# Gathers without a bounds check, one pair of edge banks, and x and bias added on VectorE in a graph network kernel

## The chip, the cores and the metric

The kernel runs on one core of one Trainium2 chip. The metric is the device time of one execution in microseconds, the median of several runs. The engines are named as in the profile: PE is TensorE, DVE is VectorE, ACT is ScalarE, POOL is GpSimd, SP is SyncE.

## The reference

There are 6250 nodes with 256 features, and 106250 edges (50000 in both directions and a loop for each node), sorted by their destination, with 64 features each. What is computed, cut to what matters:

```python
xn = layernorm(x)
# gnn: one message per edge, summed per destination
msgs = silu(concat([xn[src], edge_attr], -1) @ W + b)
agg  = segment_sum(msgs, dst, 6250)
gnn  = (agg - mean(agg)) * rsqrt(var(agg) + 1e-3) * gamma + beta
# mix: linear attention, 8 heads of 64, keys and values normalized per head
q, k, v = split(xn @ Wqkv.T);  k, v = norm(k), norm(v)
mix  = (q @ (k.T @ v) / 6250) @ Wout.T + bout
x    = x + gnn + mix
# ffn: each node goes to one of 32 experts
xf   = layernorm(x)
e    = argmax(xf @ router_w.T + router_b)
x    = x + relu(relu(xf @ W1[e] + b1[e]) @ W2[e] + b2[e])
```

## The kernel before

The nodes lie in 49 tiles of 128 rows. The work goes through three stages.

The first normalizes x, turns it and multiplies it with the node part of W; the product `y_dram` and the turned rows `xt_dram` are stored in HBM. The second, the edge stage, is the long one. Its edges are cut into 210 chunks of four groups of 128 edges (three chunks are a supertile, the last three chunks hold one group each). For each chunk POOL issues an indirect DMA per group, which fetches the rows of `y_dram` that the source indices name into `msg`, a ring of ten chunks (`gather`, L632 to L642). PE multiplies the edge features with the edge part of W into PSUM banks (`edge_products`, L690), VectorE adds the product to the gathered rows (`add_products`, L868), ScalarE applies Silu in place (L1137), and PE sums the messages into windows of 32 destinations (`segment_sums`, L715), which it then places (L724) and VectorE adds to `acc` (L888). A gather waits until the segment sums of ten chunks earlier are done.

Each engine has its own program, written out in this order by hand: one Python loop over n from 0 to 209 on PE, VectorE, ScalarE and SP, and each iteration has the chunk's own steps and some of other work. Two kinds of other work share this loop. In iterations 4 to 101 there are 98 key and value units: `keys_values(u)` multiplies into bank 6 (L739), ScalarE copies it out (L1152), squares and roots follow, VectorE scales the values (L907), and `dots` (L747) multiplies values with keys. From iteration 120 on there are the node batches, 15 of three tiles and one of four, one batch in six chunks; `batch_at(n, k)` says which batch has its step with offset k in iteration n. A batch loads `mix_xt` and `x_rows` (`c_load`, L275); PE sums bias, x and the mix product in PSUM (`c_mix`, L283 to L295); VectorE takes the statistics of the aggregate, centres it (L385), and adds it and the sum in PSUM (`c_sum`, L398); it takes statistics again, makes the normalized rows `xf` (`c_norm`, L410); PE turns them (`c_turn`, L305), ScalarE copies them, and PE and VectorE choose the expert and count ranks (`c_logits`, `c_choose`, `c_count`, `c_ranks`). In between, iterations 114 to 119 check on VectorE that no edge fell outside its window (`find_missed`, L958).

The PSUM banks in the edge stage: 0 to 3 edge products, a pair for even and a pair for odd chunks; 4 and 5 windows; 6 and 7 keys, values and dots, later the node batches.

The third stage scatters all node rows to slots ordered by expert (L1682), runs the experts over the slots and scatters the results (L1523). Its gathers and scatters keep their bounds check in both kernels.

Of the kernel before, what the change touches and what calls it, by code (L numbers as in the profile page):

```python
# [24 lines left out]
ALU = mybir.AluOpType  # L25
# [6 lines left out]
P = 128  # L32
# [57 lines left out]
def program(nc, x, attr, src, dst, base_group, base_row, w_gnn, b_gnn, gamma, beta, wq, wk_t, wv_t,  # L90
            wout_t, bout, router_t, router_b, experts, out):
    with ExitStack() as ctx:
# [78 lines left out]
        dve_tick = sem("dve_tick")  # L171
        pe_tick = sem("pe_tick")
        pool_tick = sem("pool_tick")
# [32 lines left out]
        class Buffers:  # L206
# [15 lines left out]
            bias = sb("bias", [2 * WINDOW, D], F32R)  # L222
            bias_rows = sb("bias_rows", [2 * WINDOW, P], F32R)
            bias_row = sb("bias_row", [2 * WINDOW, 2])
# [8 lines left out]
        class Semaphores:  # L233
            def __init__(self, tag):
                self.nodes_landed = sem(f"nodes_landed_{tag}")
                self.mix_summed = sem(f"mix_summed_{tag}")
                self.mix_read = sem(f"mix_read_{tag}")
# [14 lines left out]
                self.rank_kept = sem(f"rank_kept_{tag}")  # L252
# [5 lines left out]
        def region(j, m):  # L258
            if m == C_LAST:
                return banks[:, j:j + 1, 0:D]  # L260
            return banks[:, 6:7, j * D:(j + 1) * D] if j < 2 else banks[:, 7:8, 0:D]

        def turned_region(j, m):

            if m == C_LAST:
                return banks[:, j:j + 1, 0:D]
            return banks[:, 6:7, j % 2 * D:(j % 2 + 1) * D]
# [7 lines left out]
        def c_load(sp, S, n, m=CB, first=False):  # L275
            if not first:

                sp.wait_ge(S.mix_summed, n * 2)
            tiles = bass.ds(n * CB, m)
            sp.dma_start(c_buf.mix_xt[:, 0:m, :], xt_tiles[:, tiles, :]).then_inc(S.nodes_landed, 16)  # L280
            sp.dma_start(c_buf.x_rows[:, 0:m, :], x_tiles[:, tiles, :]).then_inc(S.nodes_landed, 16)

        def c_mix(pe, S, n, part, m=CB, first=False):  # L283

            if part == 0:
                pe.wait_ge(S.nodes_landed, n * 32 + 32)
                if not first:

                    pe.wait_ge(S.copied, n * 2)
            for j in part_of(part, m):  # L290
# [6 lines left out]
            ins.then_inc(S.mix_summed, 1)  # L297

        def c_turn(pe, S, n, part, m=CB):
            pe.wait_ge(S.xf_made, n + 1)  # L300
            if part == 1:
                pe.wait_ge(S.copied, n * 2 + 1)
            for j in part_of(part, m):
                for k in range(KC):
                    ins = pe.transpose(flat(turned_region(j, m))[:, k * P:(k + 1) * P], c_buf.xf[:, j, k * P:(k + 1) * P], ident[:, :])  # L305
            ins.then_inc(S.turned, 1)

        def c_logits(pe, S, n, m=CB, first=False):
            pe.wait_ge(S.copied, n * 2 + 2)
            if not first:  # L310
                pe.wait_ge(S.ranks_read, n)

            pe.matmul(banks[:, 7, 0:m * EXPERTS], ones[0:1, :], rb_rows[0:1, None, :].to_broadcast([1, m, EXPERTS]), start=True, stop=True)
            for j in range(m):
                for k in range(KC):
                    ins = pe.matmul(banks[:, 7, j * EXPERTS:(j + 1) * EXPERTS], c_buf.xf_t[:, j, k * P:(k + 1) * P], router[:, k, :],
# [3 lines left out]
        def c_count(pe, S, n, m=CB, first=False):  # L320
# [5 lines left out]
            else:  # L326
                pe.wait_ge(S.batch_added, n)
            pe.matmul(banks[:, 7, 0:m * EXPERTS], c_buf.ones[:, :], c_buf.counted[:, None, :].to_broadcast([P, m, EXPERTS]), start=True, stop=True)
# [23 lines left out]
        def c_moments(dve, S, n, which, m=CB, first=False):  # L352

            if which == 1:
                dve.wait_ge(S.mix_read, n * 2 + 2)
            dve.sem_inc(dve_tick, 1)
# [8 lines left out]
            dve.sem_inc(dve_tick, 1)  # L365
# [24 lines left out]
        def c_sum(dve, S, n, part, m=CB):  # L390

            if part == 0:
                c_invert(dve, S, n, 0, m)
                dve.wait_ge(S.centred, n + 1)
            dve.wait_ge(S.mix_summed, n * 2 + part + 1)
            for j in part_of(part, m):
# [3 lines left out]
            ins.then_inc(S.mix_read, 1)  # L400

# [12 lines left out]
        def c_choose(dve, S, n, m=CB, first=False):  # L414
# [3 lines left out]
            logits = banks[:, 7, 0:m * EXPERTS].rearrange("p (j e) -> p j e", j=m)  # L418
# [14 lines left out]
        def c_ranks(dve, S, n, m=CB):  # L433
# [8 lines left out]
            dve.tensor_reduce(rank[:, bass.ds(n * CB, m)], c_buf.own_rank[:, 0:m, :], AX.X, ALU.add).then_inc(S.rank_kept, 1)  # L442
# [4 lines left out]
        def c_pe(pe, S, n, m=CB, first=False):  # L447
            for part in range(2):
                if part == 1 and not first:
                    pe.wait_ge(S.ranks_read, n)  # L450
                c_mix(pe, S, n, part, m, first)
            pe.wait_ge(S.mix_read, n * 2 + 2)
            for part in range(2):
                c_turn(pe, S, n, part, m)
# [9 lines left out]
        def c_dve(dve, S, n, m=CB, first=False):  # L464
            c_moments(dve, S, n, 0, m, first)
            c_centre(dve, S, n, m)
            for part in range(2):
                c_sum(dve, S, n, part, m)
# [6 lines left out]
        with ExitStack() as ctx_b:  # L475
# [80 lines left out]
            with nc.Block() as block:  # L556
# [5 lines left out]
                def _(sp):  # L562
# [48 lines left out]
                    for n in range(NC):  # L611
# [11 lines left out]
                        if n == FIND_MISSED:  # L623
                            c_load(sp, S, 0, first=True)
                        b = batch_at(n, 5)
                        if b is not None:
                            c_load(sp, S, b + 1, CB if b + 1 < CN - 1 else C_LAST)
# [3 lines left out]
                def _(pool):  # L631
                    def gather(n):  # L632
# [7 lines left out]
                        for g in range(GROUPS if n < NC - QUADS else LAST_GROUPS):  # L640
                            pool.indirect_dma_start(  # L641
                                msg[:, c, g, :], None, y_dram,  # L642
                                bass.IndirectOffsetOnAxis(ap=src_i[:, n * GROUPS + g:n * GROUPS + g + 1], axis=0),
                                bounds_check=N_NODES - 1, oob_is_err=False).then_inc(gathered[c], 16)
# [44 lines left out]
                def _(pe):  # L689
                    def edge_products(n):  # L690
# [37 lines left out]
                    def keys_values(u):  # L728
# [6 lines left out]
                        else:  # L735
# [61 lines left out]
                    for n in range(NC):  # L797
# [16 lines left out]
                        if n == FIND_MISSED + STEPS:  # L814
                            pe.wait_ge(c_ready, 1)
                            pe.wait_ge(w_mix_made, 1)
                            pe.matmul(banks[:, 7, P:P + 1], ones[:, :], miss_sum[:, 0:1], start=True, stop=True).then_inc(miss_found, 1)
                        b = batch_at(n, 10)
                        if b is not None:
                            if b + 1 < CN - 1:  # L820
                                pe.wait_ge(S.mix_read, (b + 2) * 2)
                            c_logits(pe, S, b, first=(b == 0))
                        b = batch_at(n, 12)
                        if b is not None:
                            c_count(pe, S, b, first=(b == 0))
                        for part in range(2):
                            b = batch_at(n, 6 + part)
                            if b is not None:
                                c_turn(pe, S, b, part)
                        b = batch_at(n, 2)  # L830
                        if b is not None:
                            c_mix(pe, S, b, 0, first=(b == 0))
                        b = batch_at(n, 3)
                        if b is not None:
                            if b == 0:
                                pe.wait_ge(miss_known, 1)
                            if b >= 2:
                                pe.wait_ge(S.ranks_read, b - 1)
                            c_mix(pe, S, b, 1, first=(b == 0))
# [3 lines left out]
                    c_count(pe, S, b - 1)  # L843
                    c_turn(pe, S, b, 0)
                    place_windows(NS - 1)
                    c_turn(pe, S, b, 1)
# [977 lines left out]
```

## Time and profile before

| | |
|---|---|
| median of 3 runs | 1422.39 us (1420.58 to 1423.19) |
| profiled execution, its own time | 1422.76 us |
| its span | 1421.0 us |
| PE busy | 1018.6 us (72%), granted clock 0.863 |
| VectorE busy | 739.9 us (52%) |
| ScalarE busy | 687.1 us (48%) |
| POOL busy | 966.4 us (68%) |

The span runs from the first to the last instruction of the profiled execution. The busy time of an engine is the time in which at least one of its instructions ran.
### The profile page before, as it was taken

To read this page: it belongs to the slowest core of one execution; us is meant where nothing else is said; L and a number is where in the kernel's file an instruction comes from. 1 tells how busy PE (TensorE), PEld (TensorE's weight loads), DVE (VectorE), ACT (ScalarE), POOL (GpSimd) and SP (SyncE) were. 2 spreads that over 40 slices of the span, in tenths; PEclk is the share of its full clock that TensorE was granted. 3 is DMA by queue.
4 is the path that set the end of the run, shared out by engine and by line. 5 is a ranking of instruction groups with operands and counts; after the bars stand their busy time and mean duration, and the time that the engine had idled before them with its cause. 6 is when DMAs were issued, how large, how long until landed. Compare 5 with 4: busy or idle time off the path is not lost. (4 is left out here: it accounts for less than half of the span.)

```text
span 1421.0 us, 19315 instructions
## 1 busy us (share of the span) xinstructions
PE 1018.6 (72%) x6059; PEld 588.5 (41%) x6059; DVE 739.9 (52%) x1630; ACT 687.1 (48%) x937; POOL 966.4 (68%) x976
## 2 busy tenths in 40 slices
PE   5937888888888888876577778788877877100872
PEld 4823444444444444443244444444444445100551
DVE  5844555555554555553555665656556656220662
ACT  5715667676676676752134444444344443000672
POOL 3057777777777777777777777777777770076575
PEclk9978999999999999998777887988888789555897
DMA  8675565555555655544555555555555551652651
GB/s 296 237 239 146 158 176 160 156 163 160 153 153 169 171 157 157 159 125 125 149 144 146 145 145 154 145 146 145 157 166 145 145 145 38 123 147 103 182 173 61
DMA packets 140193, 218.91 MB, mean 154 GB/s; under 512 B 23189, under 2 KB 108125, under 8 KB 140096
## 3 DMA queue, kind: packets, MB, share of 16 engines
q0 software_dynamic: 47344, 129.40, 31.8%
q1 hardware_dynamic: 92752, 88.32, 22.6%
q8 instruction: 48, 0.79, 0.2%
q14 instruction: 49, 0.40, 0.1%
HBM read 181.19 MB, written 38.41 MB: 155 GB/s over the span
## 5 line engine op out<-in xcount | busy, mean ns | idle before, releaser
L641 POOL DMA_INDIRECT msg<-y_dram,src_i x831 | 838.9, 1009 | 306.7 <-issue 249.1
L868 DVE TENSOR_TENSOR msg<-msg,banks 128x1024 f32<-128x1024 f32 x210 | 256.4, 1221 | 476.7 <-DMA msg<-y_dram,src_i 471.6
L1137 ACT ACTIVATE msg<-msg 128x1024 f32<-128x1024 f32 x210 | 222.0, 1057 | 511.1 <-DVE msg L868 507.3
L701 PE MATMUL banks<-w_edge,attr_sb 64*128 64x256 f32 x1680 | 271.9, 448 | 79.3 <-DVE msg L868 77.4
L739 PE MATMUL banks<-node_rows 128*128 128x512 f32 x392 | 202.0, 639 | 75.5 <-ACT node_rows L1152 74.8
L701 PEld LDWEIGHTS banks<-w_edge,attr_sb 64*128 64x128 f32 x1680 | 163.3, 209 | 176.1 <-issue 86.4
L715 PE MATMUL banks<-msg,mask 128*32 128x256 f32 x1680 | 149.5, 432 | 0.0
L739 PEld LDWEIGHTS banks<-node_rows 128*128 128x128 f32 x392 | 69.2, 195 | 165.5 <-issue 98.8
L1682 POOL DMA_INDIRECT sorted_in<-node_rows,slot_i x49 | 50.5, 1032 | 86.8 <-POOLq L1400 72.2
L1137 ACT ACT_TABLE_LOAD x79 | 101.4, 1283 | 1.4
L1523 POOL DMA_INDIRECT out<-result,node x64 | 63.4, 991 | 35.3 <-DVE result L1650 18.2
L724 PE MATMUL banks<-window,place_mask 128*128 128x256 f32 x280 | 85.0, 429 | 1.2 <-ACT window L1143 1.2
L305 PE MATMUL banks<-ident,xf 128*128 128x128 f32 x98 | 26.2, 402 | 66.9 <-DVE xf L410 50.9
L1536 PE MATMUL banks<-ident,xf 128*128 128x128 f32 x128 | 22.5, 304 | 67.5 <-DVE xf L1633 67.5
L715 PEld LDWEIGHTS banks<-msg,mask 128*32 128x32 f32 x1680 | 34.6, 113 | 80.6 <-issue 66.0
L724 PEld LDWEIGHTS banks<-window,place_mask 128*128 128x128 f32 x280 | 51.3, 205 | 39.6 <-issue 31.8
L747 PEld LDWEIGHTS banks<-node_rows 128*128 128x128 f32 x392 | 54.0, 200 | 26.4 <-issue 25.6
L1163 ACT ACT_TABLE_LOAD x49 | 62.9, 1283 | 0.9
L894 DVE TENSOR_REDUCE head_var<-node_rows 128x16 f32<-128x1024 f32 x49 | 59.3, 1211 | 0.0
L782 PE MATMUL banks<-msg 128*128 128x256 f32 x196 | 54.4, 404 | 5.2 <-DVE msg L1005 4.3
L1633 DVE TENSOR_SCALAR xf<-slot_rows 128x256 f32<-128x256 f32 x64 | 25.1, 434 | 62.2 <-DMA slot_rows<-sorted_in 61.9
L1152 ACT COPY node_rows<-banks 128x512 f32<-128x512 f32 x98 | 55.6, 568 | 0.9 <-PE banks L739 0.9
(179 smaller groups left out, 1262.2 us busy)
## 6 DMA issues: line engine op xcount, KB each, us to landing
attr_sb<-in_attr SPq DMA_DIRECT2D x140, 192.0 KB
msg<-y_dram,src_i POOLq DMA_INDIRECT x831
sorted_in<-empty_row SPq DMA_DIRECT2D x16, 650.0 KB, 6.0
slot_rows<-sorted_in SPq DMA_DIRECT2D x16, 520.0 KB, 4.1
node_rows<-xt_dram SPq DMA_DIRECT2D x49, 128.0 KB
xt_dram<-msg SPq DMA_DIRECT2D x12, 512.0 KB, 3.4
y_dram<-msg SPq DMA_DIRECT2D x12, 512.0 KB, 3.1
mix_xt<-xt_dram SPq DMA_DIRECT2D x15, 384.0 KB
```

The costliest lines, as they stand in the source:

```text
L641: pool.indirect_dma_start(msg[:, c, g, :], None, y_dram, bass.IndirectOffsetOnAxis(ap=src_i[:, n * GROUPS + g:n * GROUPS + g + 1], axis=0) ...
L701: ins = pe.matmul(banks[:, (n % 2) * 2 + a, g * D:(g + 1) * D], attr_sb[rows, s % 2, k, g, :], w_edge[rows, :], start=True, stop=True)
L715: ins = pe.matmul(banks[g * WINDOW:(g + 1) * WINDOW, 4 + s % 2, 0:D], mask[:, s % 2, k * GROUPS + g, :], msg[:, n % RING_CHUNKS, g, :], st ...
L724: ins = pe.matmul(banks[:, 4 + s % 2, b * D:(b + 1) * D], place_mask[:, s % 2, b * P:(b + 1) * P], window[:, s % 2, :], start=True, stop=True)
L739: ins = pe.matmul(banks[:, 6, :], kv_xt[:, t % KV, k * P:(k + 1) * P], wkv[:, k, part * INNER:(part + 1) * INNER], start=(k == 0), stop=(k ...
L782: ins = pe.matmul(banks[:, 2 + j % 4, 0:D], xt[:, j % XT_RING, k * P:(k + 1) * P], w_node[:, k, :], start=(k == 0), stop=(k == KC - 1))
L868: dve.tensor_tensor(m, m, banks[:, b:b + 2, :], ALU.add).then_inc(msg_added, 1)
L894: dve.tensor_reduce(head_var[:, :], squares.rearrange("p (g d) -> p g d", d=DH), AX.X, ALU.add).then_inc(var_summed, 1)
L1137: act.activation(msg[:, c, :, :], msg[:, c, :, :], ACT.Silu).then_inc(silu_done, 1)
L1152: act.copy(kv[:, r, part * INNER:(part + 1) * INNER], banks[:, 6, :]).then_inc(kv_copied, 1)
L1163: act.activation(head_var[:, :], head_var[:, :], ACT.Sqrt, bias=eps[:, 0:1], scale=1.0 / DH).then_inc(heads_rooted, 1)
L1523: pool.indirect_dma_start(out, bass.IndirectOffsetOnAxis(ap=node[:, c % HALF:c % HALF + 1], axis=0), result[:, c % HALF, :], None, bounds_ ...
```

## The change

The indirect DMAs of `gather` lose their bound (`bounds_check=N_NODES - 1, oob_is_err=False`). The products of x with the identity and of the bias rows are gone from `c_mix`; VectorE adds the bias to the loaded rows of x (`c_rows_bias`), and after `c_sum` one more addition brings them in. All edge products go to banks 0 and 1, so those of a chunk wait for the add of the chunk before. Banks 2 and 3 now hold the key and value units in turn, and later the mix products. The steps of a node batch are moved to other iterations, and the loads of `mix_xt` and `x_rows` are issued apart. The semaphores `dve_tick`, `pe_tick`, `pool_tick` and `sp_tick`, on which nothing waits, are one. The core of the diff:

```diff
-                                bass.IndirectOffsetOnAxis(ap=src_i[...], axis=0),
-                                bounds_check=N_NODES - 1, oob_is_err=False).then_inc(gathered[c], 16)
+                                bass.IndirectOffsetOnAxis(ap=src_i[...], axis=0)).then_inc(gathered[c], 16)
...
     def edge_products(n):
-                        if n >= 2:
-                            pe.wait_ge(msg_added, n - 1)
+                        if n >= 1:
+                            pe.wait_ge(msg_added, n)
...
-                                ins = pe.matmul(banks[:, (n % 2) * 2 + a, g * D:(g + 1) * D], attr_sb[rows, s % 2, k, g, :],
+                                ins = pe.matmul(banks[:, a, g * D:(g + 1) * D], attr_sb[rows, s % 2, k, g, :],
...
     def keys_values(u):
-                            pe.wait_ge(kv_copied, u)
+                        if u >= 2:
+                            pe.wait_ge(kv_copied, u - 1)
...
-                            ins = pe.matmul(banks[:, 6, :], kv_xt[:, t % KV, k * P:(k + 1) * P],
+                            ins = pe.matmul(banks[:, 2 + u % 2, :], kv_xt[:, t % KV, k * P:(k + 1) * P],
...
+        def c_load_rows(sp, S, n, m=CB, first=False):
+            if not first:
+                sp.wait_ge(S.rows_added, n)
+            sp.dma_start(c_buf.x_rows[:, 0:m, :], x_tiles[:, bass.ds(n * CB, m), :]).then_inc(S.rows_landed, 16)
...
+        def c_mix(pe, S, n, tiles, m=CB, first=False):
+            pe.wait_ge(S.nodes_landed, n * 16 + 16)
+            if not first:
+                pe.wait_ge(S.mix_read, n)
+            for j in tiles:
                 out_j = flat(region(j, m))
-                pe.matmul(out_j, c_buf.bias_rows[:, :], c_buf.bias[:, :], start=True, stop=False)
-                pe.matmul(out_j, ident[:, :], c_buf.x_rows[:, j, :], start=False, stop=False)
                 for k in range(KC):
                     ins = pe.matmul(out_j, c_buf.mix_xt[:, j, k * P:(k + 1) * P], c_buf.w_mix[:, k, :],
-                                    start=False, stop=(k == KC - 1))
+                                    start=(k == 0), stop=(k == KC - 1))
...
+        def c_rows_bias(dve, S, n, m=CB):
+            dve.wait_ge(S.rows_landed, n * 16 + 16)
+            dve.tensor_tensor(c_buf.x_rows[:, 0:m, :], c_buf.x_rows[:, 0:m, :], c_buf.bias[:, None, :].to_broadcast([P, m, D]),
+                              ALU.add).then_inc(S.rows_biased, 1)
...
     def c_sum(dve, S, n, m=CB):
+            dve.wait_ge(S.mix_read, n + 1)
+            dve.wait_ge(S.rows_biased, n + 1)
+            rows = node_rows[:, bass.ds(n * CB, m), 0:D]
+            dve.tensor_tensor(rows, rows, c_buf.x_rows[:, 0:m, :], ALU.add).then_inc(S.rows_added, 1)
```

The offsets of the batch's steps (iteration of a batch whose first step before was 1):

| step | before | after |
|---|---|---|
| load of `mix_xt` for the next batch, SP | 5 | 2 |
| load of `x_rows` for the next batch, SP | 5 | 5 |
| mix products, PE | 2 (two tiles), 3 (one) | -2, 0, 2 (one each) |
| addition of the bias to x, VectorE | none | -1 |
| sum, VectorE | 3 (two tiles), 4 (one) | 3 (all) |
| turning, PE | 6 (two tiles), 7 (one) | 7 (all) |
| copies, ScalarE | 7, 8 | 8, 8 |
| logits, PE | 10 | 9 |
| choice, VectorE | 11 | 10 |
| counts, PE | 12 | 11 |
| ranks, VectorE | 13 | 12 |

Of the last batch's four tiles, two have their mix products in the last two iterations of the loop, and two behind it as before.

## Rows read from the trace of the kernel before

**Rows 1.** The page: busy times of the engines, and POOL's busy tenths in 40 slices.

```profile
PE 1018.6 (72%) x6059; PEld 588.5 (41%) x6059; DVE 739.9 (52%) x1630; ACT 687.1 (48%) x937; POOL 966.4 (68%) x976
...
POOL 3057777777777777777777777777777770076575
```

**Rows 2.** The page's costliest groups: the gathers and the adds of edge products.

```profile
L641 POOL DMA_INDIRECT msg<-y_dram,src_i x831 | 838.9, 1009 | 306.7 <-issue 249.1 <-DMA y_dram<-msg 53.7 <-PE banks L715 4.0
L868 DVE TENSOR_TENSOR msg<-msg,banks 128x1024 f32<-128x1024 f32 x210 | 256.4, 1221 | 476.7 <-DMA msg<-y_dram,src_i 471.6
```

**Rows 3.** Windows: stretch, busy us of five engines, granted clock, DMA share, GB/s.

```profile
200.00:600.00 400.00, 339.81 (x1934) 176.62 (x1934) 211.48 (x306) 274.25 (x332) 306.63 (x306) 0.98 0.57 160
620.00:760.00 140.00, 89.13 (x533) 48.90 (x535) 70.50 (x122) 46.11 (x54) 107.99 (x106) 0.79 0.50 136
760.00:1170.00 410.00, 318.50 (x1936) 189.96 (x1933) 240.23 (x612) 175.84 (x208) 314.88 (x312) 0.84 0.54 150
```

**Rows 4.** L641: whole; from 80 to 84 us; and POOL's timeline (start, us).

```profile
L641 POOL DMA_INDIRECT msg<-y_dram,src_i x831: 994/998/2109, 81.3 to 1172.2; - x167
...
L641 POOLq MOVE  x7: 29/29/29, 80.4 to 83.7; - x7
L641 POOL DMA_INDIRECT msg<-y_dram,src_i x2: 1026/1061/1096, 81.3 to 82.7; - x2
...
84.03 1.00 POOL L641 DMA_INDIRECT msg<-y_dram,src_i  x1 [0.30 <-issue]
85.33 0.99 POOL L641 DMA_INDIRECT msg<-y_dram,src_i  x1 [0.30 <-issue]
```

**Rows 5.** POOL's plain DMAs: one of 128 rows, and the eight loads of x.

```profile
23.98 0.58 POOL L675 DMA_DIRECT2D src_i<-in_src  x1
...
L650 POOL DMA_DIRECT2D node_rows<-in_x x8: 922/937/952, 1.4 to 23.0; - x8
```

**Rows 6.** Gathers beside VectorE's two-input operations: timeline, L907, gathers of 200:600, of 760:1170.

```profile
693.25 1.03 DVE L958 SCALAR_TENSOR_TENSOR missed<-node_rows,missed 128x840 f32<-128x840 f32 x1
693.39 1.75 POOL L641 DMA_INDIRECT msg<-y_dram,src_i  x1 [0.30 <-issue]
...
921.84 1.27 DVE L385 SCALAR_TENSOR_TENSOR node_rows<-acc,c_moments,gamma_rows 128x256 f32<-128x256 f32 x3
922.83 1.15 POOL L641 DMA_INDIRECT msg<-y_dram,src_i  x1 [0.30 <-issue]
...
L907 DVE TENSOR_TENSOR node_rows<-node_rows,kv_scale x49: 691/691/703, 134.4 to 635.9; 128x512 f32<-128x512 f32 x49
...
L641 POOL DMA_INDIRECT msg<-y_dram,src_i x306 | 306.6, 1002 | 93.3 <-issue 92.4 <-PE banks L715 0.9
...
L641 POOL DMA_INDIRECT msg<-y_dram,src_i x312 | 315.5, 1011 | 95.1 <-issue 93.6 <-PE banks L715 1.5
```

**Rows 7.** Groups by shape, 760 to 1170 us: PE's products of x and of the bias.

```profile
L293 PE MATMUL banks<-x_rows,ident 128*128 128x256 f32 x78 | 29.4, 461 | 0.0
...
L292 PE MATMUL banks<-bias,bias_rows 64*128 64x256 f32 x39 | 15.4, 394 | 12.5 <-ACT xf_t L347 12.4
```

**Rows 8.** Timelines: PE with keys and values, PE with edge products, SP with a load.

```profile
402.29 1.98 PE L739 MATMUL banks<-node_rows 128*128 128x512 f32 x4 [2.32 <-ACT node_rows L1152]
...
405.09 1.14 PE L701 MATMUL banks<-w_edge,attr_sb 64*128 64x256 f32 x8
...
693.48 2.08 PE L701 MATMUL banks<-w_edge,attr_sb 64*128 64x256 f32 x8 [4.46 <-DVE msg L868]
...
935.03 0.49 SPq L281 DMA_DIRECT2D x_rows<-in_x  x1
```

**Rows 9.** Timeline behind the last gather: VectorE's sum and statistics, PE's logits bias.

```profile
1198.29 0.87 DVE L398 SCALAR_TENSOR_TENSOR node_rows<-node_rows,c_rstd,banks 128x256 f32<-128x256 f32 x2 [2.51 <-PE banks L295]
1199.32 1.41 DVE L359 BATCH_NORM_STATS2 c_stats<-node_rows 128x6 f32<-128x256 f32 x4 [0.15 <-DVE node_rows L398]
...
1207.97 0.79 PE L313 MATMUL banks<-rb_rows,ones 1*128 1x128 f32 x2 [0.67 <-ACT xf_t L343]
```

More of the change, by code:

```diff
@@ L260, in region @@
                 return banks[:, j:j + 1, 0:D]
-            return banks[:, 6:7, j * D:(j + 1) * D] if j < 2 else banks[:, 7:8, 0:D]
+            return banks[:, 2:3, j * D:(j + 1) * D] if j < 2 else banks[:, 3:4, 0:D]
         def turned_region(j, m):
@@ L266, in turned_region @@
                 return banks[:, j:j + 1, 0:D]
-            return banks[:, 6:7, j % 2 * D:(j % 2 + 1) * D]
+            return banks[:, 6:7, j * D:(j + 1) * D] if j < 2 else banks[:, 7:8, 0:D]
         def part_of(part, m):
@@ L276, in c_load @@
             if not first:
-                sp.wait_ge(S.mix_summed, n * 2)
+                sp.wait_ge(S.mix_summed, n * CB)
             tiles = bass.ds(n * CB, m)
             sp.dma_start(c_buf.mix_xt[:, 0:m, :], xt_tiles[:, tiles, :]).then_inc(S.nodes_landed, 16)
[L281 to L290, printed above, removed]
+        def c_load_rows(sp, S, n, m=CB, first=False):
+            if not first:
+                sp.wait_ge(S.rows_added, n)
+            sp.dma_start(c_buf.x_rows[:, 0:m, :], x_tiles[:, bass.ds(n * CB, m), :]).then_inc(S.rows_landed, 16)
@@ L297, in c_mix, with c_turn @@
-            ins.then_inc(S.mix_summed, 1)
-        def c_turn(pe, S, n, part, m=CB):
+                                    start=(k == 0), stop=(k == KC - 1))
+                ins.then_inc(S.mix_summed, 1)
+        def c_turn(pe, S, n, m=CB, first=False):
             pe.wait_ge(S.xf_made, n + 1)
[L301 to L306, printed above, removed]
+            if not first:
+                pe.wait_ge(S.chosen, n)
+                pe.wait_ge(S.ranks_read, n)
+            for part in range(2):
+                for j in part_of(part, m):
+                    for k in range(KC):
+                        ins = pe.transpose(flat(turned_region(j, m))[:, k * P:(k + 1) * P], c_buf.xf[:, j, k * P:(k + 1) * P], ident[:, :])
+                ins.then_inc(S.turned, 1)
@@ L447, in c_pe @@
         def c_pe(pe, S, n, m=CB, first=False):
[L448 to L454, printed above, removed]
+            c_mix(pe, S, n, range(m), m, first)
+            c_turn(pe, S, n, m, first)
             c_logits(pe, S, n, m, first)
@@ L466, in c_dve @@
             c_centre(dve, S, n, m)
-            for part in range(2):
-                c_sum(dve, S, n, part, m)
+            c_rows_bias(dve, S, n, m)
+            c_sum(dve, S, n, m)
             c_moments(dve, S, n, 1, m)
@@ L815, in _ @@
                             pe.wait_ge(c_ready, 1)
-                            pe.wait_ge(w_mix_made, 1)
                             pe.matmul(banks[:, 7, P:P + 1], ones[:, :], miss_sum[:, 0:1], start=True, stop=True).then_inc(miss_found, 1)
-                        b = batch_at(n, 10)
+                        b = batch_at(n, -2)
                         if b is not None:
[L820 to L823, printed above, removed]
+                            if b == 0:
+                                pe.wait_ge(w_mix_made, 1)
+                            c_mix(pe, S, b, [2], first=(b == 0))
+                        b = batch_at(n, 0)
                         if b is not None:
[L825 to L829, printed above, removed]
+                            c_mix(pe, S, b, [0], first=(b == 0))
                         b = batch_at(n, 2)
                         if b is not None:
-                            c_mix(pe, S, b, 0, first=(b == 0))
-                        b = batch_at(n, 3)
+                            c_mix(pe, S, b, [1], first=(b == 0))
+                        b = batch_at(n, 7)
                         if b is not None:
@@ L1122, in _ @@
                     c_centre(dve, S, b + 1, C_LAST)
-                    for part in range(2):
-                        c_sum(dve, S, b + 1, part, C_LAST)
+                    c_sum(dve, S, b + 1, C_LAST)
                     c_moments(dve, S, b + 1, 1, C_LAST)
@@ L1151, in copy_kv @@
                             act.wait_ge(*((v_scaled, t + 1 - KV) if part == 0 else (dots_done, t + 1 - KV)))
-                        act.copy(kv[:, r, part * INNER:(part + 1) * INNER], banks[:, 6, :]).then_inc(kv_copied, 1)
+                        act.copy(kv[:, r, part * INNER:(part + 1) * INNER], banks[:, 2 + u % 2, :]).then_inc(kv_copied, 1)
                     def square(t):
```

124 lines of the change are left out of this document (62 added, 62 removed).

## The prediction

> **What bounds the kernel now.** Four views, in this order. First the page's busy times and slices, which don't settle it: PE is busy 72%, POOL 68%, and POOL's digit stands at 7, never higher, from the fourth slice to the thirty-third [rows 1]. Then the groups of instructions: the 831 gathers of the edge stage (L641) take 1.009 us each, with 249 us of "issue" in the gaps before them. The adds of edge products (L868) are idle for 472 us until a gather lands, while POOL waits for PE only 4.0 us in total: the others wait for POOL, and POOL for none of them [rows 2]. Then the windows: in 200 to 600 us 306 gathers, 76.5 chunks of four, so one chunk each 5.23 us; PE is busy 339.8 us of the 400, 4.44 us a chunk at a granted clock of 0.98. In 760 to 1170 us 78 chunks, 5.26 us each, PE 318.5 us (4.08 a chunk, clock 0.84), VectorE 240.2 us (3.08) [rows 3]. Last POOL's own timeline: a gather starts each 1.30 us, 1.00 busy and 0.30 of gap, from the first ones on, when no buffer can be short yet [rows 4]. So from 81 us to 1173 us the kernel runs at POOL's pace, and all else has slack: 0.8 us a chunk on PE in the first part, 1.2 in the second, 2.2 on VectorE. From the first start at 81.3 to the last at 1172.2 it is 1.314 us a gather over 830 steps, of which 1.302 is the steady pace and the rest gathers that were held up.
>
 Bounds: nothing, or all that a gather costs over a plain DMA of 128 rows, which takes 0.58 us: 1.30 - 0.58 = 0.72 us [rows 5]. Below nothing is left out: the same addresses are made with fewer comparisons. The nearest row to a price for a simple step per row is that of the loads of x: plain DMAs of 256 to 896 rows all take 922 to 952 ns, so up to 640 rows more cost 30 ns [rows 5] (from 128 rows to 256 it is 0.34 us, but there the pattern gains a dimension, which the check doesn't). A comparison for 128 rows should be of that kind; I take 25 ns. 831 x 0.025 = 20.8 us less.
>
> **x and the bias on VectorE.** PE loses one bias product and two identity products per tile: 15.4 + 29.4 us in 760 to 1170, so 0.57 us a chunk, 4.08 to 3.51 [rows 7]. PE isn't the bound there, so this is worth nothing now; it would count if POOL's pace fell below 4.1 us a chunk. VectorE gains two additions of 128x768 per batch, both with two operands in SBUF. By the additions of 128x512 (0.69 us, [rows 6]) and 128x1024 (1.22 us, [rows 2]) each takes 0.96 us: 1.92 us per six chunks, 3.08 to 3.40 us a chunk, under 5.26. Their own time is hidden by the wait for gathers; without that cover it would be 15 x 1.92 = 29 us. What isn't hidden is what they do to POOL. In the trace a gather that starts while VectorE works on two SBUF operands is held until that ends: L958 runs from 693.25 for 1.03 us, the gather from 693.39 takes 1.75 instead of 1.00; L385 follows three times in a row from 921.84, and the gather of 922.83 takes 1.15 [rows 6]. A gather's read of its indices falls into an operation of length d with the chance d/1.30 and then loses d/2 on average: 0.96 x 0.96 / 2.6 = 0.35 us, for 30 operations 10.6 us. The lower end comes from L907: in 200 to 600 gathers average 1002 ns against a standing 998, so 1.2 us lost to some 38 such additions, 0.03 us each, 0.05 at the longer length, 1.5 us for 30. In 760 to 1170 the average is 1011, 4.1 us lost to 39 operations of L385 and the masks, 0.1 us each. I take 5 us more, between the ends.
>
> The Trainium skill says this too ("SBUF — State Buffer", section "SBUF: two separate sides"): a VectorE operation with two SBUF inputs holds a port pair that a GpSimd operation reading SBUF must wait for, for the whole instruction. By that rule, the trace agrees (1.75 us against 1.00), and the sum would be the 10.6 us end if the starts were unrelated. The same rule speaks against the change: it moves work from PE, which has room, to the one engine that can hold POOL.
>
> **One pair of edge banks.** edge_products(n+1) now waits for the add of chunk n, not n-1. Queued behind it on PE are the segment sums, placing, keys and values, and the node steps of that iteration, which ScalarE and VectorE wait for. Chain per chunk: add 1.22 us [rows 2], then edge products, 1.14 us at full clock or 2.08 us at the lower one (693.48, where PE stood idle before) [rows 8], so 2.4 to 3.3 us against 5.2 between landings. It fits, and the next gather is never behind it: POOL waits only for segment sums ten chunks back. I cost it at nothing; if gathers no longer hid it, its floor is 3.3 us a chunk.
>
> **Two key/value banks, shifted batches.** kv(u) waited up to 2.32 us for ScalarE's copy of unit u-1 [rows 8] and now waits for that of u-2; c_turn, now in the iteration behind the one that makes xf, finds it done. Both remove idle time of PE, which isn't the bound: nothing. The load of x rows leaves SP (0.49 us of issue, [rows 8]) three chunks after that of mix_xt and behind an attribute load, one chunk before VectorE wants it; if it lands late, VectorE stands in front of an add whose gather comes 5.2 us after the last, with 5.26 - 3.40 = 1.9 us of idle time a chunk to take it: hidden as well.
>
> **The tail.** After the last gather the sum of the last batch waits for PE until 1198.29, and its statistics start at 1199.32 [rows 9]. Two of four tiles are now multiplied in the loop, and the other two lose 0.8 us of products each. Sums can follow from 1194.9: four by 0.43, then one addition of 1.22, statistics at 1198.1, 1.1 us sooner; the bias addition of 1.22 ahead of the last add of a block gives 0.6 back; turning all four tiles at once brings the logits (1207.97) 0.8 forward. Together 1.3 less, with a trace's spread between nothing and 3; I take 1.
>
> **The sum.** Against the profiled execution's own 1422.8 us (span 1421.0 and 1.8 around it, 0.4 over the median 1422.39): 1422.8 - 20.8 + 5 - 1 = 1406.0 us. With the check worth 10 to 70 ns this case reaches from 1418 to 1368.
>
> **Rivals.** *The check is free and VectorE holds POOL.* If the comparison is made anyway or beside other work, POOL's pace stays 1.302 us, and the new additions are all that touches the bound: 1422.8 + 5 - 1 = 1426.8 us (1421 to 1433). It decides as soon as the check is worth less than 6 ns a gather, 5 us in all. For it: plain DMAs show how little a row more costs. Against it: a gather costs 0.72 us over a plain one, and something per index fills that.
>
> The Trainium skill leans to this rival ("DMA: Bandwidth & Descriptors", section "Anatomy of one DMA"), calling descriptor generation small, many descriptors coming before their cost shows; for plain DMAs the trace agrees (922 to 952 ns), for gathers it doesn't (1.30 us of POOL each).
>
> *The check is dear.* If it is behind the 0.30 us gap, as a read of a bound before the step starts, gathers follow at 1.00 us, 4.0 a chunk. Then PE bounds the key/value part, 4.44 us a chunk: (5.23 - 4.44) x 98 = 77 us less, reached from 0.20 us off a gather on; in the other 109 chunks POOL, PE's 3.51 and VectorE's 3.40 with their waits on each other give about 4.1: 1.16 x 109 = 126. 1422.8 - 203 + 4 = 1224 us. More off a gather would bring little more. For it: the gap is there only at gathers, none at plain DMAs. Against it: nothing shows what fills it.
>
> *PE's clock falls.* The new wait puts PE's idle time in front of each chunk's edge products. Where PE is idle most (620 to 760) the granted clock is 0.79 against 0.98 before it [rows 3]. PE becomes the bound in the key/value part below 0.98 x 4.44 / 5.23 = 0.83; at 0.75 a chunk takes 5.80, 98 x 0.57 = 56 us more, 1483 us. Against it: PE's share of idle time doesn't change, and its waits for ScalarE go.
>
> **Chances.** Forecast 0.37, free check 0.35, dear check 0.20, clock 0.08. The range 1290 to 1432 holds the first two and the upper third of the third; its rest and the fourth, 0.2, are out. What a measurement of this kernel can tell from no change is 0.2%, 2.8 us, so faster is under 1419.5 and slower over 1425.2. Faster: 0.37 + 0.20 = 0.57; of the free check 0.13 is no change and 0.22 slower; slower with the clock 0.30.
>
> **What would show it.** The distance between steady gather starts, 1.275 us; 1.302 is the free check, near 1.0 the dear one. No MOVE at L641. Longer gathers beside the 30 new additions, some 0.17 us each on average. L868 still idle for landings, not for PE. PE's clock about 0.98 in the key/value part. Block end some 43 us after the last gather. I am wrong in kind if adds of chunks wait for edge products, or if gathers wait for segment sums for more than some us.

## The result, and the profile after

| | before | after |
|---|---|---|
| median | 1421.41 us (8 runs, 1420.44 to 1424.69) | 1387.23 us (8 runs, 1385.62 to 1391.81) |
| ratio | | 0.9759, interval 0.9746 to 0.9772 |
| profiled execution, its own time | 1422.76 us | 1384.85 us |
| span | 1421.0 us | 1382.9 us |
| POOL busy | 966.4 us | 928.5 us |
| PE busy, granted clock | 1018.6 us, 0.863 | 978.6 us, 0.856 |
| VectorE busy | 739.9 us | 766.5 us |

The change makes the kernel 34.2 us faster, 2.4%. The forecast was 16.4 us, from the 1422.39 us known then to 1406.0. In the profile of the changed kernel the groups of the gathers (now L653) and of the adds of edge products (L875), which answer to [rows 2], read:

```profile
L653 POOL DMA_INDIRECT msg<-y_dram,src_i x831 | 801.3, 964 | 305.7 <-issue 238.8
L875 DVE TENSOR_TENSOR msg<-msg,banks 128x1024 f32<-128x1024 f32 x210 | 256.1, 1220 | 382.9 <-DMA msg<-y_dram,src_i 362.2
```

A gather is 45 ns shorter on average, and VectorE's adds still wait for gathers, 362 us of their 383 idle. Line L653 by itself and the window 200 to 600 us (columns as in rows 3) answer to [rows 4] and [rows 3]:

```profile
L653 POOL DMA_INDIRECT msg<-y_dram,src_i x831: 942/946/2860, 82.9 to 1136.0; - x167
  issue: 238.8, 784
...
200.00:600.00 400.00, 354.87 (x2023) 189.76 (x2023) 218.44 (x318) 286.11 (x346) 303.43 (x318) 0.97 0.60 164
```

What gathers and adds waited for PE, in the whole execution (us in total, times, longest):

```profile
DVE msg L875 <- PE banks L712: 20.2, 12, 2.5
POOL msg L653 <- PE banks L726: 14.0, 46, 0.3
```

Before the change these sums were 4.7 and 4.0 us. But no wait of POOL is longer than 0.3 us, the gap that every gather has, so the gathers are never behind PE. The median gather is 946 ns where it was 998, no MOVE is listed for the line any more, and the gap in front of a gather is 0.305 us as before. 318 gathers fit into 400 us where 306 did. The clock is 0.97 (0.98 before). From the two traces, the span falls apart at the gathers' first and last start and the first scatter into the slots (L1682 before, L1686 after):

| stretch | before | after | difference |
|---|---|---|---|
| to the first gather | 81.3 | 82.9 | +1.6 |
| first to last gather | 1090.9 | 1053.1 | -37.8 |
| last gather to first scatter | 73.2 | 70.3 | -2.9 |
| first scatter to the end | 175.6 | 176.6 | +1.0 |
| span | 1421.0 | 1382.9 | -38.1 |

In the second row, 830 steps by 0.052 us of median are 43.2 us less. 5.4 us come back: gathers that are longer than the median one add up to 15.8 us, before to 10.2.

### The profile page after: what moved, and what is told of

Same layout as the page of the kernel before. It is cut to its first block and busy times, and to the rows that moved or that the text cites. A ratio compares the mean times of both kernels' runs of the same rounds, so it can differ in the third digit from the quotient of the medians.

```text
span 1382.9 us, 18262 instructions
## 1 busy us (share of the span) xinstructions
PE 978.6 (71%) x5912; PEld 576.7 (42%) x5912; DVE 766.5 (55%) x1656; ACT 689.0 (50%) x937; POOL 928.5 (67%) x976
## 5 line engine op out<-in xcount | busy, mean ns | idle before, releaser
L653 POOL DMA_INDIRECT msg<-y_dram,src_i x831 | 801.3, 964 | 305.7 <-issue 238.8
L875 DVE TENSOR_TENSOR msg<-msg,banks 128x1024 f32<-128x1024 f32 x210 | 256.1, 1220 | 382.9 <-DMA msg<-y_dram,src_i 362.2
L712 PE MATMUL banks<-w_edge,attr_sb 64*128 64x256 f32 x1680 | 277.7, 455 | 238.2 <-DVE msg L875 235.9
L712 PEld LDWEIGHTS banks<-w_edge,attr_sb 64*128 64x128 f32 x1680 | 169.9, 213 | 337.2 <-DVE msg L875 203.1
L750 PE MATMUL banks<-node_rows 128*128 128x512 f32 x392 | 197.0, 626 | 0.0
L726 PE MATMUL banks<-msg,mask 128*32 128x256 f32 x1680 | 153.1, 441 | 0.0
L1686 POOL DMA_INDIRECT sorted_in<-node_rows,slot_i x49 | 50.5, 1032 | 84.0 <-POOLq L1404 69.3
L1540 PE MATMUL banks<-ident,xf 128*128 128x128 f32 x128 | 22.5, 304 | 67.2 <-DVE xf L1637 67.2
L294 PE MATMUL banks<-w_mix,mix_xt 128*128 128x256 f32 x196 | 68.0, 481 | 0.0
L735 PEld LDWEIGHTS banks<-window,place_mask 128*128 128x128 f32 x280 | 51.7, 206 | 37.7 <-issue 33.2
```

Of the source, the lines that this page charges most:

```text
L653: pool.indirect_dma_start(msg[:, c, g, :], None, y_dram, bass.IndirectOffsetOnAxis(ap=src_i[:, n * GROUPS + g:n * GROUPS + g + 1], axis=0) ...
L712: ins = pe.matmul(banks[:, a, g * D:(g + 1) * D], attr_sb[rows, s % 2, k, g, :], w_edge[rows, :], start=True, stop=True)
L726: ins = pe.matmul(banks[g * WINDOW:(g + 1) * WINDOW, 4 + s % 2, 0:D], mask[:, s % 2, k * GROUPS + g, :], msg[:, n % RING_CHUNKS, g, :], st ...
L735: ins = pe.matmul(banks[:, 4 + s % 2, b * D:(b + 1) * D], place_mask[:, s % 2, b * P:(b + 1) * P], window[:, s % 2, :], start=True, stop=True)
L750: ins = pe.matmul(banks[:, 2 + u % 2, :], kv_xt[:, t % KV, k * P:(k + 1) * P], wkv[:, k, part * INNER:(part + 1) * INNER], start=(k == 0), ...
L875: dve.tensor_tensor(m, m, banks[:, 0:2, :], ALU.add).then_inc(msg_added, 1)
```

## The experiments

The theory after the result: the check alone gains, 52 ns a gather, and the rest of the change loses a little by holding gathers. The rivals: banks and order carry part of the gain, or the additions cost by their own length.

**e1.** The kernel before without the check, nothing else.

```diff
-                                bass.IndirectOffsetOnAxis(ap=src_i[:, n * GROUPS + g:n * GROUPS + g + 1], axis=0),
-                                bounds_check=N_NODES - 1, oob_is_err=False).then_inc(gathered[c], 16)
+                                bass.IndirectOffsetOnAxis(ap=src_i[:, n * GROUPS + g:n * GROUPS + g + 1], axis=0)).then_inc(gathered[c], 16)
```

> The kernel before with one edit: the 831 gathers lose their bounds check. Theory (the check is a fixed part of every gather, 52 ns, and the only part of the change that gains): gathers of 946 ns with a gap of 0.305 us, 831 x 0.052 = 43 us less than before, and none of the time for which the two new additions hold gathers (4.7 us): 1378 us, some 8 us under the changed kernel. Rival (the banks and the shifted batches carry part of the gain, PE being too late for the faster gathers with the old order): gathers of 946 ns, but POOL waits for segment sums, and the time stays at 1387 us or above. Rival (the shorter gathers come from something else than the check): gathers of 998 ns and 1421 us.

Measured: 1380.55 us, ratio 0.9713 (0.9699 to 0.9727). Its gathers, by line:

```profile
L641 POOL DMA_INDIRECT msg<-y_dram,src_i x831: 942/946/2193, 79.1 to 1126.3; - x167
  PE banks L714: 5.8, 19
```

This one edit makes gathers of 946 ns and takes 40.9 us, more than the whole change does. PE's old order keeps up: POOL waits for segment sums for 5.8 us in all. From the first gather to the last its profile has 1047.2 us, 43.7 less than before. Of 43.2 us computed from the medians 2.3 are missing in the timed runs; held gathers come to 9.9 us here and 10.2 before, so they don't explain it, and it stays open.

**e2.** The changed kernel with the check back (the reverse edit in `gather`).

> The changed kernel with the bounds check back on its 831 gathers, all else as changed. Theory: gathers of 998 ns, 1387 + 43 = 1430 us less what a shorter tail brings, so 1424 to 1430 us, slower than the kernel before by the time for which VectorE's new additions hold gathers. Rival (banks and order gain by themselves): under 1419 us.

Measured: 1427.04 us, ratio 1.0044 (1.0031 to 1.0057): slower than the kernel before. Gathers are 998 ns again. All that the change does beside the check costs 5.6 us. It is the rival of the forecast, 1426.8 us, made to happen: a free check and VectorE holding POOL.

**e3.** The changed kernel with both new additions on one column of 256, so x and the bias are left out of the others.

```diff
-            dve.tensor_tensor(c_buf.x_rows[:, 0:m, :], c_buf.x_rows[:, 0:m, :], c_buf.bias[:, None, :].to_broadcast([P, m, D]),
+            dve.tensor_tensor(c_buf.x_rows[:, 0:m, 0:1], c_buf.x_rows[:, 0:m, 0:1], c_buf.bias[:, None, 0:1].to_broadcast([P, m, 1]),
...
-            dve.tensor_tensor(rows, rows, c_buf.x_rows[:, 0:m, :], ALU.add).then_inc(S.rows_added, 1)
+            dve.tensor_tensor(rows[:, :, 0:1], rows[:, :, 0:1], c_buf.x_rows[:, 0:m, 0:1], ALU.add).then_inc(S.rows_added, 1)
```

> The changed kernel, but both additions on VectorE (bias to the rows of x, and those rows to the sum) work on one column of 256: x and the bias are left out of the other columns. Theory (the two additions hold some gathers until they end, and their own time is hidden): 1387 - 4.7 = 1382 us, and no gather is stretched beside their lines. Rival (they delay VectorE's own chain, on which the adds of chunks wait, so their 15 x 1.9 us count): 1387 - 29 = 1358 us. Rival (they cost nothing): 1387 us.

Measured: 1380.65 us, ratio 0.9705 (0.9691 to 0.9718), 6.6 us under the changed kernel and level with e1. So the additions cost 6.6 us, far from 29. Whether by their length or by what they hold, e3 can't say, as it takes both away.

**e4.** Behind the end of the kernel before, nine groups of 12 gathers, each drained before the next.

The added code in short form, without its semaphores:

```python
for i in range(12): pool.indirect_dma_start(fetched[0:n, i, :], None, y_dram, at(i, n), bounds_check=N_NODES - 1, oob_is_err=False)
for i in range(12): pool.indirect_dma_start(fetched[0:n, i, :], None, y_dram, at(i, n))         # n = 128, 64, 32
# then n = 128 without the check, VectorE working back to back beside it:
dve.tensor_tensor(third, left, right, ALU.add)                # 128x768, both operands in SBUF
dve.tensor_tensor(third, left, banks[:, 0:3, 0:D], ALU.add)   # one operand in PSUM
dve.tensor_scalar(third, left, 1.0, None, ALU.mult)           # one operand, in SBUF
```

> The kernel before with a block behind its end: nine groups of 12 gathers, each group drained before the next: with and without the check for 128, 64 and 32 indices, then without it for 128 indices beside VectorE working back to back on additions of 128x768 with both operands in SBUF, on such additions with one operand in PSUM, and on a multiplication by 1.0 of 128x768 in SBUF. Theory A (the check is a comparison per index): 52 ns at 128 indices, 26 at 64, 13 at 32. Theory B (it is a fixed step per DMA): 52 ns at all three. Where the gap of 0.305 us stays at all six, it has nothing to do with the check. With both operands in SBUF gathers take up to 1 us longer, with one in PSUM 946 ns; the multiplication is open: 946 ns if only two operands hold POOL, longer if a one-operand operation of SBUF on SBUF does it too.

Measured, by line (minimum/median/maximum in ns): with and without the check for 128, 64 and 32 indices, and beside the three kinds of VectorE work.

```profile
L1794 POOL DMA_INDIRECT fetched<-y_dram,src_i x12: 994/998/1043, 1419.6 to 1434.0; - x12
...
L1797 POOL DMA_INDIRECT fetched<-y_dram,src_i x12: 942/946/962, 1437.1 to 1450.9; - x12
...
L1800 POOL DMA_INDIRECT fetched<-y_dram,src_i x12: 932/938/969, 1454.5 to 1468.2; - x12
...
L1803 POOL DMA_INDIRECT fetched<-y_dram,src_i x12: 893/900/913, 1471.0 to 1484.3; - x12
...
L1806 POOL DMA_INDIRECT fetched<-y_dram,src_i x12: 900/904/929, 1487.6 to 1500.9; - x12
...
L1809 POOL DMA_INDIRECT fetched<-y_dram,src_i x12: 861/866/872, 1503.5 to 1516.4; - x12
...
L1813 POOL DMA_INDIRECT fetched<-y_dram,src_i x12: 946/1428/1434, 1519.5 to 1536.9; - x12
...
L1818 POOL DMA_INDIRECT fetched<-y_dram,src_i x12: 942/943/944, 1540.5 to 1554.2; - x12
...
L1823 POOL DMA_INDIRECT fetched<-y_dram,src_i x12: 942/1178/1386, 1557.8 to 1573.3; - x12
```

The check costs 52 ns at 128 indices and 38 ns at 64 and at 32. Neither theory holds as put: three quarters of it are a fixed step, and there is a part that grows between 64 and 128. The whole gather is like that: 866, 900 and 946 ns, some 0.8 ns an index on about 840 ns that don't depend on their number, and 0.30 us of gap in each of the six groups. Beside additions with two SBUF operands the median gather takes 1428 ns, beside those with one operand in PSUM 943, beside a multiplication of SBUF by a constant 1178. The timeline of the first of these shows the pattern (columns as in rows 4):

```profile
1524.11 0.95 DVE L1852 TENSOR_TENSOR fourth<-left,right 128x768 f32<-128x768 f32 x1
1524.45 1.43 POOL L1813 DMA_INDIRECT fetched<-y_dram,src_i  x1 [0.30 <-issue]
1524.98 0.95 DVE L1852 TENSOR_TENSOR third<-left,right 128x768 f32<-128x768 f32 x1
1525.85 0.95 DVE L1852 TENSOR_TENSOR fourth<-left,right 128x768 f32<-128x768 f32 x1
1526.19 1.43 POOL L1813 DMA_INDIRECT fetched<-y_dram,src_i  x1 [0.30 <-issue]
```

Each gather begins 0.34 us into an addition and takes 0.48 us more than 946 ns. Of the addition 0.61 us are left at its start, so by my reading what is held is a step some 0.13 us into the gather, and it goes on when that addition ends, though the next one follows without a pause. Gathers and additions also fall into step here, one gather in 1.73 us for two additions that start 0.87 us apart, so 1428 ns belongs to this pattern and isn't the price of any one meeting. Beside the multiplications both sides lose: where a gather starts beside one, the multiplication itself takes 0.62 us instead of 0.56.

**e5.** The changed kernel with x and the bias added in PSUM: the same result, more work for VectorE, but no new operation with two SBUF operands.

```diff
-            dve.tensor_tensor(c_buf.x_rows[:, 0:m, :], c_buf.x_rows[:, 0:m, :], c_buf.bias[:, None, :].to_broadcast([P, m, D]),
...
+            for j in range(m):
+                ins = dve.tensor_tensor(region(j, m), region(j, m), c_buf.x_rows[:, j:j + 1, :], ALU.add)
+            ins.then_inc(S.rows_biased, 1)
+            dve.wait_ge(S.rows_biased, n + 1)
+            for j in range(m):
+                ins = dve.tensor_tensor(region(j, m), region(j, m), c_buf.bias[:, None, :], ALU.add)
...
-            dve.tensor_tensor(rows, rows, c_buf.x_rows[:, 0:m, :], ALU.add).then_inc(S.rows_added, 1)
```

> The changed kernel, but VectorE adds x and the bias to the mix products where they lie, in PSUM, before the sum: two additions of 128x256 per tile instead of two of 128x768 per batch, each with only one operand in SBUF. VectorE's own work grows from 1.9 to some 2.9 us a batch. Theory (the additions cost by holding gathers, their own time is hidden): 4.7 us less than the changed kernel, 1382 us, no gather stretched beside the new lines. Rival (they cost by their length in VectorE's order of work, on which the adds of chunks wait): 15 x 1 us more, 1402 us. The kernel without them at all measured 1380.65 us and can't tell the two apart.

Measured: 1383.34 us, ratio 0.9731 (0.9718 to 0.9744). VectorE's additions grow from 1.92 to 6 x 0.43 = 2.6 us a batch, and the kernel is 3.9 us faster than the changed one. The gathers of the node batches, 720 to 1130 us, in the changed kernel and in e5:

```profile
L653 POOL DMA_INDIRECT msg<-y_dram,src_i x324 | 313.0, 966 | 98.7 <-issue 92.6 <-PE banks L726 6.1
```

```profile
L655 POOL DMA_INDIRECT msg<-y_dram,src_i x326 | 311.5, 955 | 99.3 <-issue 96.6 <-PE banks L728 2.7
```

966 ns became 955, and first to last gather takes 1048.4 us instead of 1053.1. The timed runs tell the hold apart from the length: longer work that doesn't hold is cheaper. One profile of each would not be enough for the gathers, but the same stretch of the others bears it out: 956 ns in e3 and 960 in e8, where no wide addition is left beside the gathers, and 985 in e10, which has them. Behind the last gather, where nothing can be held, its length does count: 75.2 us to the first scatter instead of 70.3.

**e6.** e1, and the 49 scatters into the slots without their check as well.

```diff
-                        pool.indirect_dma_start(sorted_in, bass.IndirectOffsetOnAxis(ap=slot_i[:, t:t + 1], axis=0), node_rows[:, t, :], None,
-                                                bounds_check=SLOT_TILES * P - 1, oob_is_err=False).then_inc(scattered, 16)
+                        pool.indirect_dma_start(sorted_in, bass.IndirectOffsetOnAxis(ap=slot_i[:, t:t + 1], axis=0), node_rows[:, t, :],
+                                                None).then_inc(scattered, 16)
```

> The kernel before without the check at the 831 gathers and at the 49 scatters into the slots, whose indices are always in bounds. Theory (the check costs a scatter what it costs a gather, 52 ns, and the scatters stand one behind the other on the path that ends last): 49 x 0.052 = 2.5 us less than the 1380.55 us without the check at the gathers alone, 1378 us, scatters of 0.932 us instead of 0.984. Rival (it is cheaper or free where the indices name the rows written): 1380.5 us and scatters of 0.984 us.

Measured: 1382.61 us, ratio 0.9729 (0.9711 to 0.9747), not told from e1. A miss: a scatter takes 971 ns instead of 984, 13 ns and not 52, 0.6 us for all 49, less than the timing can see.

```profile
L1681 POOL DMA_INDIRECT sorted_in<-node_rows,slot_i x49: 967/971/3240, 1202.8 to 1266.4; - x49
```

**e7.** e1, and one pair of edge banks, alone.

```diff
-                        if n >= 2:
-                            pe.wait_ge(msg_added, n - 1)
+                        if n >= 1:
+                            pe.wait_ge(msg_added, n)
...
-                                ins = pe.matmul(banks[:, (n % 2) * 2 + a, g * D:(g + 1) * D], attr_sb[rows, s % 2, k, g, :],
+                                ins = pe.matmul(banks[:, a, g * D:(g + 1) * D], attr_sb[rows, s % 2, k, g, :],
```

> The kernel before without the check at the gathers, and with one pair of edge banks, as changed, all else as before. Theory (the new wait of the edge products for the add of the chunk before is hidden by the 5.0 us between chunks): the time without this edit, 1380.55 us, within 2 us; the edge products' waits for VectorE grow from 63 us to over 200, and POOL still waits for segment sums for only some us. Rival (with keys and values still in one bank PE falls behind and the ring of ten chunks fills): POOL waits for segment sums for tens of us, 1390 us or more.

Measured: 1386.67 us, ratio 0.9759 (0.974 to 0.9779), 6.1 us over e1, and 4.1 over e6, which ran on the same chip: my theory missed. But the rival's sign isn't there either. Its waits, of the whole execution (us in total, times, longest):

```profile
POOL msg L641 <- PE banks L714: 9.1, 30, 0.3
PE banks L700 <- DVE msg L866: 199.0, 102, 18.8
```

PE's wait for VectorE tripled as expected (62.7 us in e1), and POOL's wait for PE stayed at 9.1 us, never over 0.3 at a time, the gap that every gather has. The ring of chunks isn't full. What grew is the time for which gathers are held, 9.9 us in e1 to 15.2 here, most of it beside the masks (L871, 5.1 us) and the scaling of values (L905, 3.9 us), two operations that the edit doesn't touch. In e9, the kernel of e1 once more, it is 11.5 us. The stretch with the scaling of values, 110 to 600 us, shows the same in the other profiles: gathers average 953 to 955 ns with two pairs of banks (e1, e6, e9) and 959 to 964 with one pair (the changed kernel, e3, e5, e7, e8, e10), so 2 to 4 us over some 390 gathers. That the new wait moves these operations against the gathers is my reading; no run shows why. Behind the last gather it costs 2.9 us more (76.9 against 74.0), where the last chunks' products wait for the adds before them: the last add starts 15.2 us after the last gather instead of 12.4. The two spans differ by 12.3 us, twice what the timed runs do, and 3.8 of that lie before the first gather, 1.8 of them even before the first edge product, where the edit does nothing.

**e8, e9, e10.** e5 with the wide additions kept for the last batch (`if m == CB:` around the new ones), and e1 and the changed kernel once more, all on one chip.

> As e5, but the last batch, where no gather is left to be held, keeps the wide additions of the changed kernel. Theory (the additions in PSUM gain 4.8 us in the gather stage and lose 4.9 us behind it, where VectorE's own time counts): gather stage 1048 us as in e5, from the last gather to the first scatter 70 to 71 us, 1379 us in all, level with or a little under the kernel before without the check. Rival (the difference behind the last gather is spread between executions and not the form of the additions): 1383 us as e5.

> The kernel of e1 again, on another chip, beside e8 and the changed kernel: how far the time for which gathers are held, and the single steps of the bookkeeping, vary between executions of one kernel. Theory: 1380 us, 6 to 7 us under the changed kernel on the same chip, gathers held for 10 us, 2 more or less. Rival (the lead of e1 was a matter of that chip or run): within 3 us of the changed kernel.

> The changed kernel again on the same chip. Theory: 1387 us, gathers held for 15 to 16 us, 4 to 5 of them beside the two new additions. Rival: gathers held for 10 to 12 us, and the time within 3 us of e9.

Measured: e8 1381.82 us, ratio 0.9719 (0.9701 to 0.9737). Behind the last gather it has 71.3 us, as the theory says, but its gather stage took 1053.2 us and not 1048, and the timed runs don't tell it from e5. Gathers were held for 15.3 us, as long as in the changed kernel, though no wide addition ran beside them; 5.0 us of it stand beside the scaling of values, 2.5 in e5, a step that the two kernels share. e9 1379.74 us, ratio 0.9707 (0.9688 to 0.9726); e10 1389.25 us, ratio 0.976 (0.9737 to 0.9784). The lead of the single edit stands: over both runs 1379.8 us (10 executions) against 1387.7 (13). In e10's profile gathers were held for 22.4 us, 8.3 of them beside the two new additions, where the first profile has 15.8 and 4.7. One such place:

```profile
911.67 0.95 POOL L653 DMA_INDIRECT msg<-y_dram,src_i  x1 [0.30 <-PE banks L726]
912.75 0.96 DVE L397 TENSOR_TENSOR x_rows<-x_rows,bias 128x768 f32<-128x768 f32 x1 [2.52 <-DMA x_rows<-in_x]
912.92 1.60 POOL L653 DMA_INDIRECT msg<-y_dram,src_i  x1 [0.30 <-issue]
914.83 0.94 POOL L653 DMA_INDIRECT msg<-y_dram,src_i  x1 [0.30 <-issue]
```

The gather of 912.92 starts 0.17 us into the addition and takes 1.60 us instead of 0.95. The held time isn't a constant of a kernel: it differs by several us between executions, and so do the times (1382.97 to 1390.36 in e10).

The best version found is e1 and e9: the kernel before without its check at the gathers, 1379.8 us. Like every version without the check, it relies on source indices that are always in bounds; nothing stands in the check's place.

## Why the prediction was wrong, point by point

**What bounds the kernel: right.** POOL's pace sets the edge stage in both kernels; 52 ns off a gather came through as 40.9 of 43.2 us (e1). One of the two signs named for being wrong in kind is there in part: adds of chunks wait for edge products, 20.2 us in 12 waits. It isn't the new bank order that does it, as e1 with the old one has 30.3 us, and behind a gap that never exceeds 0.3 us it doesn't reach POOL.

**MOVE and gap: right.** The MOVEs went and the gap stayed 0.305 us. The dear check, a rival at 1224 us, would have needed that gap.

**The check's price: the step that failed.** The prediction took 25 ns, from plain DMAs in which up to 640 more rows cost 30 ns, as a step per row. It measured 52 ns, and 38 ns of it are there at 64 and at 32 indices alike (e4). The row it was sized by shows what a further row costs; a gather is nearly all fixed cost, and so is its check. With 52 in the place of 25 the sum reads 1422.8 - 43.2 + 5 - 1 = 1383.6, against 1384.85 of the profiled execution. From the median of 1421.41 it reads 1382.2 against 1387.23: of the 5.0 us left 2.3 are those missing in e1, 1.6 the additions, and 1.1 stays open. The bounds, nothing and 0.72 us, held, as did the case's own 10 to 70 ns; the value taken was half the true one, and that alone halves the forecast gain.

**The additions' length and hold: right in kind, a little small.** The prediction had 0.96 us each and 5 us together. They take 957 ns and cost 6.6 us (e3); that their length isn't the reason e5 shows, and the gathers beside them are seen to be held, for 4.7 to 8.3 us in the profiles, 0.16 to 0.28 us an addition. The forecast's 0.1 us for the shorter operations divides 4.1 us by the 39 of L385 alone; with the 26 masks of that stretch it is 0.06, but the 5 us taken doesn't hang on it. VectorE waits 41.5 us for the rows of x to land, at most 4.2 at a time, more than the 1.9 us of idle time that I set against it, and still hidden: e3 has 37 us of the same wait and is level with e1.

The Trainium skill ("SBUF — State Buffer", section "Who interferes with whom") names copies and tensor_scalar as able to hold the pair by a mode of their own, beside additions of two SBUF inputs. By that rule e4's multiplication can hold gathers as well, and it does, 1178 ns against 946.

**One pair of edge banks at nothing: wrong when alone.** It costs 4 to 6 us (e7). In the changed kernel the shifted batches and the second key and value bank give about as much back: e3, which has all of these and not the additions, is level with e1, which has none. The profiles put the return behind the last gather, 70.7 us in e3 against 76.9 in e7; the longer gathers of 110 to 600 us stay (959 ns and more). So the net was nothing, for a reason that the prediction didn't have. It counted the chain of a chunk against the pace, which holds, and not the longer gathers, nor the last chunks, whose chain stands behind the last gather.

**The tail: right in kind, too small.** Forecast 1 us less, 2.9 in the profiles (70.3 to 70.7 us in the changed kernel, e2 and e3, 72.4 in e10, against 73.2 to 74.3 with the old order). The rows that answer to [rows 9]:

```profile
1159.98 1.23 DVE L413 TENSOR_TENSOR node_rows<-node_rows,x_rows 128x1024 f32<-128x1024 f32 x1
1161.35 1.41 DVE L363 BATCH_NORM_STATS2 c_stats<-node_rows 128x6 f32<-128x256 f32 x4
...
1169.17 0.79 PE L316 MATMUL banks<-rb_rows,ones 1*128 1x128 f32 x2 [0.67 <-ACT xf_t L347]
```

Counted from the last gather, the statistics come at 25.4 instead of 27.1 us and the logits at 33.2 instead of 35.8.

**The clock: right.** 0.97 against 0.98 in 200 to 600 us; that rival didn't happen.

## What to carry to other kernels

Where POOL's indirect DMAs set the pace, price a gather by itself: with and without each option, at two sizes, beside each kind of VectorE work. It costs one probe and would have settled the term that failed. An option's price counts there by the number of gathers, 831 times 52 ns here, though it is 13 ns at a scatter of the same kernel; and work moved to VectorE should read at least one operand from PSUM, even where that makes it longer.

## What the runs showed of the hardware

- A bounds check costs a gather 52 ns at 128 indices, 38 ns at 64 and at 32, and a scatter of 128 rows 13 ns (984 to 971).
- A gather without it takes 946 ns of POOL at 128 indices, 900 at 64, 866 at 32, and 0.30 us of gap whatever its size and check.
- VectorE operations of 128x768 back to back make a gather 1428 ns with two SBUF operands, 1178 ns with one SBUF operand and a constant, and 943 ns with one operand in PSUM. A gather held by an addition with two SBUF operands goes on at the end of that addition, as far as the times show.
- Beside gathers a multiplication of SBUF by a constant takes 0.62 us instead of 0.56: there the hold goes both ways.
- How long gathers are held moves by several us between executions of one kernel (9.9 and 11.5 us in e1 and e9, 15.8 and 22.4 in the changed kernel and e10).
